# Masked attention: the odd reciprocal before the next first maximum, and one copy of transposes per step on ScalarE

**Trace summary.** The page is one execution under the profiler, slowest core; times in us unless marked ns, Lnnn a source line. Parts: engine busy times, 40 slices in busy tenths (PEclk is TensorE's granted clock), DMA queues, the critical chain, the costliest instruction groups (busy, mean ns, idle before and its releaser), DMA issues.

```text
span 4268.4 us, 51565 instructions
## 1 busy us (share of the span) xinstructions
PE 3664.9 (86%) x16584; PEld 1754.4 (41%) x16584; DVE 3042.8 (71%) x4067; ACT 2334.3 (55%) x4237; POOL 2359.6 (55%) x1238
## 2 busy tenths in 40 slices
PE   7979989889769997789898989999889886787785
PEld 3444444444459995222222222222222221445453
DVE  3565557556641113599999999999999999456656
ACT  4465455545622223776777776767767763352443
POOL 2354345335530003588988898889998886240230
PEclk9999999999989998799989899999998986898898
DMA  6000000000068885344434344444444344000000
GB/s 236 21 6 11 20 16 2 21 16 11 1 247 312 316 316 187 90 108 115 116 107 112 109 110 116 112 118 114 113 112 111 109 115 140 10 11 10 11 1 10
DMA packets 189508, 407.51 MB, mean 95 GB/s; under 512 B 30320, under 2 KB 76272, under 8 KB 183504
## 3 DMA queue, kind: packets, MB, share of 16 engines
q1 hardware_dynamic: 184320, 391.05, 29.4%
q0 software_dynamic: 4944, 13.51, 0.9%
HBM read 304.43 MB, written 32.90 MB: 79 GB/s over the span
## 4 chain that ended last, share of the span: by engine, by line
DVE 38%; PE 25%; issue 16%; POOL 16%; ACT 2%; SPq 2%; DMA 1%; POOLq 0%; DVEq 0%; ACTq 0%
DVE AR L2145 20%; POOL AR L741 11%; DVE PS L2137 11%; PE PS L1502 6%; PE PS L1512 3%; POOL AR L854 3%; PE PS L1302 3%; PE PS L1310 2%; PE PS L1343 2%; PE PS L1330 2%; PE PS L1623 1%; SPq L520 1%; PE PS L1530 1%; PE PS L1365 1%; DVE bst_e L2175 1%
## 5 line engine op out<-in xcount | busy, mean ns | idle before, releaser
L854 POOL TENSOR_TENSOR AR<-AR 128x1024 f32<-128x1024 f32 x512 | 1213.2, 2381 | 246.3 <-DVE AR L2145 244.2
L2145 DVE TENSOR_TENSOR_SCAN AR<-AR,PS 128x1024 f32<-128x1024 f32 x512 | 1169.7, 2284 | 18.4 <-ACT AR L1162 2.8
L741 POOL TENSOR_TENSOR AR<-AR,rden 128x1024 f32<-128x1024 f32 x320 | 605.4, 1893 | 910.3 <-DVE rden L1850 843.4
L1162 ACT ACTIVATE AR<-AR,mcol 128x511 f32<-128x511 f32 x1024 | 671.5, 711 | 108.4 <-DVE AR L2145 106.2
L2137 DVE TENSOR_TENSOR PS<-AR,PS 128x1024 f32<-128x1024 f32 x512 | 628.8, 1228 | 35.7 <-DMA AR<-AR 13.9
L1623 PE MATMUL PS<-AR,upper 128*64 128x512 f32 x2048 | 635.8, 703 | 3.4 <-POOL AR L854 3.4
L1343 PE MATMUL PS<-ident,AR 128*128 128x128 f32 x2560 | 350.7, 280 | 105.5 <-POOL AR L741 90.4
L1343 PEld LDWEIGHTS PS<-ident,AR 128*128 128x128 f32 x2560 | 276.0, 141 | 332.1 <-POOL AR L741 216.9
L1608 PE MATMUL PS<-AR,sel 64*64 64x512 bf16 x1024 | 227.1, 440 | 188.5 <-DVE PS L2137 188.0
L928 ACT ACTIVATE AR<-PS 128x512 f32<-128x512 f32 x320 | 189.6, 593 | 260.0 <-PE PS L1343 259.0
L1330 PE MATMUL PS<-AR 32*128 32x512 f32 (+1 forms) x1280 | 295.1, 653 | 21.3 <-ACT e L921 11.5
(11 more groups left out here) (277 smaller groups left out, 4991.5 us busy)
## 6 DMA issues: line engine op xcount, KB each, us to landing
AR<-mid_cs SPq DMA_DIRECT2D x1024, 128.0 KB, 3.0
AR<-in_xw SPq DMA_DIRECT2D x39, 3072.0 KB, 10.4
AR<-AR SPq DMA_DIRECT2D x512, 128.0 KB, 2.9
mid_xs<-AR SPq DMA_DIRECT2D x32, 512.0 KB, 7.8
AR<-mid_xs SPq DMA_DIRECT2D x39, 128.0 KB, 9.5
mid_ys<-AR POOLq DMA_DIRECT2D x39, 128.0 KB, 8.0
AR<-in_ctx SPq DMA_DIRECT2D x8, 512.0 KB, 5.5
AR<-in_mask SPq DMA_DIRECT2D x4, 1024.0 KB, 5.2
```

The costliest lines, as they stand in the source:

```text
L741: pool.tensor_tensor(probs[:, i % 4], probs[:, i % 4], rden[:, i % 4, :].rearrange("p (q o) -> p q o", o=1).to_broadcast([P, 2, 512]), ALU ...
L854: pool.tensor_tensor(m_HC[:, W % 3], m_H[:, W % 3, :].rearrange("p (c s) -> p c s", c=2), m_cb[:, W % 4:W % 4 + 1, :].to_broadcast([P, 2, ...
L1162: ins = act.activation(m_dA[:, W % 4, half, 1:512], m_dlr[:, G % 2, half, 1:512], ACT.Exp, scale=mcol[:, i // B, at:at + 1])
L2145: v.tensor_tensor_scan(m_H[:, W % 3, :], m_dA[:, W % 4].rearrange("p c s -> p (c s)"), PS[:, 4:6, :].rearrange("p c s -> p (c s)"), 0.0, A ...
```

**Starting point.**

| | before |
|---|---|
| time, median of 3 runs | 4279.05 us |
| time of the profiled execution | 4270.09 us |
| its span | 4268.4 us |
| mean granted clock of TensorE | 0.922 |
| PE busy | 3664.9 us (86%) |
| DVE busy | 3042.8 us (71%) |
| ScalarE (ACT) busy | 2334.3 us (55%) |
| GpSimd (POOL) busy | 2359.6 us (55%) |
| masked maxima (L1868) | 256 of 669 to 693 ns |

**Computes.**

```python
q = proj(query, Wq, bq) + pos_bias          # (b, 16, 512, 16)
k = proj(key, Wk, bk) + pos_bias
v = proj(key, Wv, bv)
scores = jnp.einsum('bhqd,bhkd->bhqk', q, k) / jnp.float32(math.sqrt(D_K))
scores = jnp.where(m == 0, jnp.float32(-1000000000.0), scores)
p_attn = jax.nn.softmax(scores, axis=-1)
out = jnp.einsum('bhqk,bhkd->bhqd', p_attn, v)
```

**Modification.** On ScalarE, the masked attention loses its own order (at even steps the copies of steps i-3 and i-2, then the exponentials of i; at odd steps only exponentials) and gets the one of the other attentions: at each step the copy of step i-3, then the exponentials of step i. On DVE, the reciprocal of odd step i-1 is issued before the two maxima of even step i, behind the copy; it was issued between these two maxima.

```diff
@@ ScalarE, attend
                 for i in range(n + LAG):
-                    if at == AT_B and i % 2 == 0:
-                        for k in (i - LAG, i - LAG + 1):
-                            if 0 <= k < n:
-                                copy(k)
-                    if i >= LAG and at != AT_B:
+                    if i >= LAG:
                         copy(i - LAG)
                     if i < n:
                         exps(i)
@@ DVE, attend
                     if masked:
                         copy(i - LAG)
-                        if i % 2 == 0 and i >= n:
+                        if i % 2 == 0:
                             inverse_of(i - 1)
...
                             for q in range(2):
                                 ins = v.tensor_tensor_reduce(b_S[:, i % 2, q, :], PS[:, 2 * (i % 2) + q, :], b_neg[:, i % 8 // 2, :],
                                                              -1.0, 3.0e38, ALU.add, ALU.min, nm[:, i % 4, q:q + 1])
-                                if q == 0 and i % 2 == 0:
-                                    inverse_of(i - 1)
                             ins.then_inc(smax, 1)
```

**Predicted.** The prediction took a new ring through ScalarE's copy to bound masked attention: 14 pairs at 6.4 us, 90 us against 79.6, so 10 us a batch, 40 for four, giving 4318 us, range 4292 to 4330.

**Outcome.** Slower: a run takes 1.4% more time than it did.

| | before | changed |
|---|---|---|
| median | 4280.67 us (4 runs, 4277.48 to 4283.27) | 4342.07 us (4 runs, 4334.07 to 4348.83) |
| ratio | | 1.0143, 95% interval 1.0131 to 1.0156 |
| profiled execution, its span | 4270.09, 4268.4 us | 4334.07, 4332.4 us |
| mean granted clock of TensorE | 0.922 | 0.918 |
| first to last masked maximum, sum of four batches | 347.64 us | 403.00 us |

The change costs 61 us. The last line of the table sums, over the four batches, the stretch from the start of a batch's first masked maximum to the start of its last. Of the 64 us between the two profiled spans, 55.4 lie in these four stretches.

What follows compares the result with a forecast made beforehand.

Steps and rivals of the forecast that it cites:

- this ring: masked attention, per pair: maxima 1.37, exponentials 1.43, copy 0.57, transposes to scores 1.59, scores to maximum 1.36; 6.4 us with hand-offs.
- PE's terms in it: masked attention, in each pair after the change: transposes to scores 1.59 us, scores to next maximum 1.36 us.
- the first pair stays: masked attention, start of each batch: the first pair has no copy yet and keeps its estimated 4.4 us.
- the 14 others: masked attention, later pairs of each batch: 14 x 6.4 = 90 us instead of about 79.6.
- the new place of the reciprocal: DVE, masked attention: the odd reciprocal need not wait for scores, which takes up to 0.7 us out of a pair's old ring.
- the old ring: masked attention before, 5.76 us a pair: first maximum, odd reciprocal, GpSimd scaling, transposes, next pair's scores, next maximum.
- The rival: masked attention: copy off the ring, reciprocal's 0.7 us saved in some 12 pairs of four batches, 34 us; faster, chance 0.07.
- nothing hides the loss: after the masked attention: projections and normalisation need the last step, so all 40 us of four batches show.

**Why the prediction missed.**

The change was made of two parts: ScalarE's copy of one step's transposes moved behind the exponentials at even steps, and VectorE's reciprocal of odd steps moved ahead of the next maximum. The kernel went from 4280.67 to 4342.07 us (+61); forecast were 4318 (+39), in a range from 4292 to 4330. PE is TensorE. A pair below is two steps, from one even step's first maximum to the next; odd and even transposes are those of odd and even steps.

**The main cause is ScalarE's new order of copies.** With that part alone in the kernel before, it took 4335.86 us against 4280.92. It works in two ways; their sizes are sums over the four masked stretches of one profiled execution of each kernel.

1. *A ring over three engines, 32.5 us.* PE may not write the odd transposes before ScalarE has copied the even ones out; that copy now stands behind the exponentials of the same pair; and PE issues the next scores behind those transposes. So each pair is maxima, exponentials, copy, transposes, scores in a row, 6.37 us where it was 5.76. The forecast saw this ring, said 6.4 us, and said that the other part of the change would not help as it isn't in it. That held: with TensorE's clock kept up, every steady pair took 6.37 us.
2. *A fall of TensorE's clock, 22.9 us. This is the step that failed.* The forecast took the ring's durations as rows of the kernel before have them and multiplied 6.4 us by 14 pairs, so it took PE's terms in it (transposes to scores 1.59, scores to maximum 1.36) as constants and put nothing for the clock. Those rows stand at the full granted clock. The ring leaves PE idle for 2.08 us ahead of the odd transposes of a steady pair, where it was 1.43, and in 3 or 4 pairs of a batch PE came back at a granted clock of 0.50 and the pair took 7.9 us. With two useless matmuls in that gap, the clock stayed at 1.00 in all four batches, the long pairs were gone, and the kernel took 4315.28 us. The Trainium skill, in "TensorE: Matmul & The Clock Gate", section "Part 1: The HAM clock gate (the "warmup" mystery)", says that a hardware monitor gates PE's clock by how busy PE has been recently. The filled gap agrees: PE was busy for 92.9 of 95.05 us of a stretch, and the granted clock was 1.00.

**Point by point.**

- *Forecast: the first pair stays, the 14 others take the ring's 6.4 us, 40 us in all.* Mis-sized by a little. The first pair took 4.59 us, not 3.94 as before, since the reciprocal ahead of the maximum waits for the exponentials. With the gap filled, and so an undisturbed clock, the next two took 5.8, and only 12 took 6.37: 4.58 + 2 x 5.80 + 12 x 6.37 = 92.6 us against the kernel before's 84.0. So the ring is worth 8.6 us a batch between even maxima rather than 10, and 32.5 us in all, also since one pair before had a fall of the clock of its own (6.87 us). That the gap-filled kernel's 4315.28 us lies close to the 4318 forecast is in part luck: its ring cost less than the forecast's 40 us, and some 2 us came from outside the masked stretches.
- *Forecast: the new place of the reciprocal takes up to 0.7 us out of the old ring.* Right in its direction, and hidden in the changed kernel as forecast. Alone it made the kernel 0.9969 as long (4269.02 us), with 5.4 us a pair: not 0.7 but about 0.35 us, since the next limit, by GpSimd's scaling, ScalarE's copy and the even exponentials, stands at 5.37 us.
- *The rival: the copy is off the ring, the reciprocal's gain is left, and the kernel takes 4245 us.* The copy was on the ring: PE's transposes waited 123.8 us for ScalarE's copy.
- *Forecast: nothing hides the loss.* Right: of 64 us between the two profiled spans, 55.4 lie between the masked maxima.

What stays open: some 6 us of the 61. Outside the four stretches, the five profiled executions took 3920.8 us (before), 3929.4 (changed), 3939.3 (reciprocal alone), 3929.0 (copies alone) and 3938.5 (gap filled), so they differ by 18 us where the code is the same, and the profiled execution of the kernel before, 4270.09 us, is 10 us below its median. Four of them have one wait of 9.1 to 10.5 us of ScalarE, some 510 to 520 us after the last masked stretch, on something that the trace doesn't name; the profiled execution of the kernel before has none there. As the kernel with the reciprocal alone has it too, it doesn't come from the new order of copies alone, and no run shows what it comes from. The runs don't tell the changed kernel from the one with the copies alone (4334.07 to 4348.83 and 4334.05 to 4341.91 us).

**What to carry to other kernels.**

Before an instruction is moved behind another on an in-order engine, follow who waits for it and whether that waiter stands ahead of the work that feeds the engine again: a ring of maxima, exponentials, copy, transposes and scores cost 0.61 us a pair although no engine got more work. When a forecast lengthens TensorE's idle time, give the clock a term of its own: here it was 41% of what the masked stretches lost (22.9 of 55.4 us). And measure the parts of a two-part change apart: one of these was a gain of 12 us that the other hid.

**What was not expected of the hardware.**

TensorE's granted clock fell to 0.50 in a steady pattern of 4.29 us busy in 6.37, with one idle time of 2.08 us in each pair; the longest idle time in the masked stretches of the changed kernel was 2.51 us. In the kernel before it held at 1.00 in all steady pairs, about 4.3 us busy in 5.76, with one idle time of 1.41 to 1.45 us. But the length of a single idle time doesn't decide alone. The one fall of the kernel before came in a pair of 6.87 us, and neither in it nor in the two pairs before it was PE idle for longer than 1.13 us; in the other three batches the same pair, with idle times of the same lengths, kept a clock of 1.00 and took 5.36 or 5.37 us. What does decide is not shown by these runs.

In the steady part of the changed kernel the long pairs stood three or four pairs apart. Each fall cost 1.50 to 1.59 us, and the clock was back at 1.00 within some 4 us. Work that computes nothing was free there and worth 26.8 us.
